# A third shared sequence moved behind the expert blocks, the choice begun earlier, and loops written out

### Which function is being tuned?

```python
x = x + _layernorm(attn(_layernorm(x)))
x = x + _layernorm(ffn0(_layernorm(x)))      # the change acts here
x = x + _layernorm(ssm(_layernorm(x)))       # and on the head of this
x = x + _layernorm(ffn1(_layernorm(x)))

def ffn0(t):
    scores = softmax(t @ gate_w.T)
    weights, indices = top_k(scores, 2)
    y = 0
    for e in range(16):
        w_e = sum(where(indices == e, weights, 0.0), axis=-1)
        y = y + swiglu(t, w1[e], w3[e], w2[e]) * w_e[:, None]
    return y + swiglu(t, sw1, sw3, sw2)      # the shared expert, 352 wide
```

### What does the change do?

The shared expert is computed for 13 sequences ahead of the blocks, where it was 14. The choice, the ranks and the scatters are yielded earlier in that stage. There are 79 blocks, where there were 80. Normalising, turning, up products and two of the three gated products of the first late sequence are issued with the last block. A third late sequence is spread over the end of the tail's head and its first period. The scaling of `w_out` and the making of `neg_a` stand at the end of the shared stage, ahead of the blocks. The hardware loops of attention and tail are replaced by the same steps written out.

```diff
-SLOTS = 80
+SLOTS = 79
+FILLED = 80
-CHOICE = {(0, 0): (0,), (0, 1): (1, 2, 3), (0, 2): (4, 5, 6, 7), (1, 2): (8, 9), (2, 0): (10,), (2, 2): (11, 12), (3, 0): (13,),
+CHOICE = {(0, 0): (0,), (0, 1): (1, 2, 3), (0, 2): (4, 5, 6, 7), (1, 1): (8,), (1, 2): (9, 10), (2, 1): (11, 12), (2, 2): (13,),
           (4, 0): (14,)}
-RANKS = {(1, 1): 0, (2, 1): 1}
-SCATTERS_FROM = 3
+RANKS = {(1, 1): 0, (2, 0): 1}
+SCATTERS_FROM = 2
-EARLY = 14
+EARLY = 13
 def shared_steps(chunks):
-    places = chunks * (EARLY - SCATTERS_FROM - 1)
+    places = chunks * (EARLY - SCATTERS_FROM) - 3
...
-            place = chunks * (t - SCATTERS_FROM) + c + 1
+            place = chunks * (t - SCATTERS_FROM) + c - 1
...
+def block_steps():
+    for b in (0, 1):
+        yield "fetch", b
+    yield "turn_x", 0
+    yield "up", 0
+    for b in range(SLOTS):
...
+        if b == SLOTS - 1:
+            yield "late_norm", b
+        if b > 0:
+            yield "down", b - 1
+        yield "turn", b
...
+    yield "late_turn", SLOTS - 1
+    yield "down", SLOTS - 1
+    yield "late_up", SLOTS - 1
...
+        if what == "late_up":
+            for c in range(m.shared_chunks):
+                if c == m.shared_chunks - 1:
+                    pe.wait_ge(m.by_ready, SLOTS)
+                late_step("l_up", EARLY, EARLY % 2, c)
...
     def head(self):
-        a, b = range(EARLY, B)
+        a, b, c = range(EARLY, B)
         yield "c_fetch", 0, 0, 0
-        for what, t, i in (("l_norm", a, 0), ("l_turn", a, 0), ("l_up", a, 0), ("c_sum", 0, 0), ("l_up", a, 1), ("c_sum", 0, 1),
-                           ("l_up", a, 2), ("l_h", a, 0), ("c_norm", 0, 0), ("l_h", a, 1), ("c_fetch", 1, 0),
-                           ("experts", 0, 0), ("norm", 0, 0), ("l_h", a, 2), ("l_norm", b, 0), ("norm", 0, 1),
+        for what, t, i in (("l_h", a, 2), ("l_norm", b, 0), ("c_sum", 0, 0), ("c_sum", 0, 1),
+                           ("c_norm", 0, 0), ("c_fetch", 1, 0), ("experts", 0, 0), ("norm", 0, 0), ("norm", 0, 1),
...
-                           ("silu", 0, 0), ("decay_in", 0, 0), ("l_down", b, 0), ("c_sum", 1, 0), ("c_sum", 1, 1),
+                           ("silu", 0, 0), ("decay_in", 0, 0), ("l_down", b, 0), ("l_norm", c, 0), ("l_turn", c, 0), ("c_sum", 1, 0), ("c_sum", 1, 1),
                            ("c_norm", 1, 0), ("turn_c", 0, 0), ("turn_c", 0, 1),
-                           ("norm", 1, 0), ("norm", 1, 1), ("turn_x", 1, 0), ("xdt", 0, 0)):
+                           ("norm", 1, 0), ("norm", 1, 1), ("turn_x", 1, 0), ("xdt", 0, 0), ("l_up", c, 0)):
             yield what, t, t % 2, i
-        yield from self.period(0, 0)
+        late = {("scan", 0, 0): (("l_h", 0),), ("feat", 1, 0): (("l_up", 1),), ("weight", 0, 1): (("l_h", 1),),
+                ("feat", 1, 1): (("l_up", 2),), ("weight", 0, 3): (("l_h", 2), ("l_down", 0))}
+        for what, t, par, i in self.period(0, 0):
+            yield what, t, par, i
+            for step, n in late.get((what, t, i), ()):
+                yield step, c, c % 2, n
...
-    go_through(m, dve, step, chain, 2 * (8 + 2 + 9 + 4 + 2 + 3 + 2 + 6 + E + 2))
+    go_all(m, step)
```

More of the change, by code:

```diff
@@ L34, in __init__ @@
     def __init__(self, eng, sem):
-        self.eng, self.sem, self.count, self.turns = eng, sem, 0, 0
+        self.eng, self.sem, self.count = eng, sem, 0
     def link(self, ins):
@@ L39, in link @@
         self.count += 1
-        self.eng.wait_ge(self.sem, self.count + self.turns)
+        self.eng.wait_ge(self.sem, self.count)
 def own_wait(k, eng):
@@ L62, in go_all @@
             step(*s)
[L63 to L80, removed]
     for s in layer.rest():
@@ L430, in shared_steps @@
     assert tile == TILES
[L433 to L441, removed]
+def block_steps():
[4 more added lines that the diff above has]
+    for b in range(SLOTS):
+        if b + 1 < SLOTS:
+            yield "turn_x", b + 1
+        if b + 2 < SLOTS:
+            yield "fetch", b + 2
+        if b == SLOTS - 1:
[3 more added lines that the diff above has]
+        yield "turn", b
+        if b + 1 < SLOTS:
+            yield "up", b + 1
+    yield "late_turn", SLOTS - 1
+    yield "down", SLOTS - 1
+    yield "late_up", SLOTS - 1
 class SparseMoe:
@@ L462, in __init__ @@
         self.ups = EARLY * self.shared_chunks
-        self.blocks = Steps(SLOTS, block_tile, ("fetch0", "fetch1", "turn_x", "up"), ("down",), 4, ROWS)
         self.zeroed = k.sem("moe0_zeroed")
@@ L535, in wait_finished @@
     def wait_finished(self, eng):
-        for kept in self.kept:
-            eng.wait_ge(kept, self.SCATTERED + 16 * SLOTS // RESULTS)
+        for r, kept in enumerate(self.kept):
+            eng.wait_ge(kept, self.SCATTERED + 16 * ((SLOTS - r + RESULTS - 1) // RESULTS))
         for par, stored in enumerate(self.stored):
@@ L593, in sparse_tensor, with load_expert, block @@
     pe.wait_ge(m.table_ready, 1)
[L597 to L609, removed]
+    experts, late_step = {}, late_tensor(k, k.late, pe)
+    def load_expert(b):
+        experts[b] = pe.value_load(m.table[0:1, b:b + 1], min_val=0, max_val=E - 1)
+    for b in (0, 1):
+        load_expert(b)
+    def block(what, b):
+        par, row = b % 2, b % ROWS
         if what == "turn_x":
@@ L615, in block @@
         if what == "up":
-            expert = expert_of(b, 1)
             pe.wait_ge(m.xT_ready, EARLY + b + 1)
@@ L621, in block @@
                 last = nc.tensor.matmul(k.bank[:, 2 + par, 0:2 * inter], m.xT[:, par, c, :],
-                                        cols(m.w_up[:, c, :], expert, 2 * inter), start=(c == 0), stop=(c == KD - 1))
+                                        cols(m.w_up[:, c, :], experts[b], 2 * inter), start=(c == 0), stop=(c == KD - 1))
             last.then_inc(m.up_full, 1)
-            if begun(b):
-                expert_of(b - 1, 0)
-            place[0] += 1
         if what == "turn":
@@ L635, in block @@
         if what == "down":
-            expert = expert_of(b, -1)
             pe.wait_ge(m.hT_ready, b + 1)
@@ L642, in block @@
                 last = nc.tensor.matmul(k.bank[:, 6 + par, 0:D], m.hT[0:m.half, par, c, :],
-                                        w_down[0:m.half, bass.ds(expert * 2 * D + c * D, D)],
+                                        w_down[0:m.half, bass.ds(experts[b] * 2 * D + c * D, D)],
                                         start=(c == 0), stop=(c == 1))
             last.then_inc(m.y_full, 1)
-            if not isinstance(b, int) or b + 2 < SLOTS:
-                expert_of(b + 2, 1)
-    go_all(m.blocks, block)
+            if b + 2 < SLOTS:
+                load_expert(b + 2)
+        if what == "late_turn":
+            pe.wait_ge(m.by_ready, SLOTS - 1)
+            late_step("l_turn", EARLY, EARLY % 2, 0)
+        if what == "late_up":
[3 more added lines that the diff above has]
+                late_step("l_up", EARLY, EARLY % 2, c)
+    for what, b in block_steps():
+        block(what, b)
 def sparse_scalar(k, m, act):
     nc, inter = k.nc, m.inter
+    late_step = late_scalar(k, k.late, act)
     _, exponentials = choice_of(k, m, None, range(SEQ_TILES * CHOSEN, TILES), 1, m.late_score,
@@ L676, in shared, with block @@
             exponentials()
+            act.wait_ge(k.ssm.log_ready, 1)
+            nc.scalar.activation(k.ssm.pos_a[:], k.ssm.a_lim[:], ACT.Exp).then_inc(k.ssm.log_ready, 1)
     for what in shared_steps(m.shared_chunks):
         shared(*what)
-    def block(what, b, row):
-        par = row % 2 if row is not None else None
+    def block(what, b):
+        par, row = b % 2, b % ROWS
         if what == "turn_x":
@@ L760, in normalise @@
         return normalised(k, to, t)
+    ssm, late_step = k.ssm, late_vector(k, k.late, dve)
+    dve.wait_ge(ssm.loaded, ssm.LOADS)
+    v.tensor_scalar(ssm.a_lim[:], ssm.a_log[:], 88.0, None, ALU.min).then_inc(ssm.log_ready, 1)
     count = m.count.rearrange("p (e t) -> p e t", e=E)
@@ L829, in sparse_vector, with block @@
         shared(*what)
-    seen = [0]
-    def block(what, b, row):
-        par = row % 2 if row is not None else None
+    for f in range(FT):
+        last = v.tensor_scalar(ssm.w_out[:, f, :], ssm.w_out[:, f, :], ssm.norm_w[:, f:f + 1], None, ALU.mult)
+    last.then_inc(ssm.w_out_ready, 1)
+    dve.wait_ge(ssm.log_ready, 2)
+    link(v.tensor_scalar(ssm.neg_a[:], ssm.pos_a[:], -1.0, None, ALU.mult))
+    def block(what, b):
+        par, row = b % 2, b % ROWS
         if what == "up":
-            r = seen[0] % RESULTS
-            seen[0] += 1
+            r = b % RESULTS
             dve.wait_ge(m.silu_ready, m.ups + b + 1)
@@ L847, in block @@
             dve.wait_ge(m.y_full, EARLY + b + 1)
-            r = (seen[0] - (1 if isinstance(b, int) and b == SLOTS - 1 else 2)) % RESULTS
-            v.tensor_copy(m.result[:, r, :], k.bank[:, 6 + par, 0:D]).then_inc(m.by_ready, 1)
-    go_all(m.blocks, block)
+            v.tensor_copy(m.result[:, b % RESULTS, :], k.bank[:, 6 + par, 0:D]).then_inc(m.by_ready, 1)
```

(60 more changed lines are left out.)

### What does the profiler show before the change?

How to read it: one execution, slowest core, us unless ns; L and a number is a source line. 1 busy time by engine, 2 the same in 40 slices (tenths; PEclk the granted TensorE clock), 3 DMA queues, 4 the chain that set the end, 5 groups by cost and what they waited for, 6 DMA issues and landing times.

```text
span 1866.6 us, 32573 instructions
## 1 busy us (share of the span) xinstructions
PE 1790.9 (96%) x10023; PEld 1413.0 (76%) x10024; DVE 1271.5 (68%) x3640; ACT 778.1 (42%) x1579; POOL 452.2 (24%) x678
## 2 busy tenths in 40 slices
PE   8999999989989997769999999999999999999998
PEld 5566666578867775558888888888888888888887
DVE  5787777467523334677787787878878778877843
ACT  2676777632233333444334334333433433443221
POOL 2455555515734443011001001100100100110000
PEclk9999999999999998879999999999999999999999
DMA  9920000002333332520220121022022112202210
GB/s 355 215 44 1 0 0 1 1 6 99 133 99 106 105 108 83 214 85 1 92 85 30 68 91 58 33 91 86 6 90 85 44 52 91 85 6 74 69 52 12
DMA packets 92160, 138.17 MB, mean 74 GB/s; under 512 B 18564, under 2 KB 76164, under 8 KB 91524
## 3 DMA queue, kind: packets, MB, share of 16 engines
q1 hardware_dynamic: 85124, 117.83, 20.0%
q0 software_dynamic: 6912, 18.92, 2.9%
HBM read 98.51 MB, written 38.22 MB: 73 GB/s over the span
## 4 chain that ended last, share of the span: by engine, by line
PE 44%; issue 39%; DVE 9%; POOL 4%; ACT 2%; DMA 1%; DVEq 0%; POOLq 0%; SPq 0%; ACTq 0%
PE bank L621 5%; PE bank L194 5%; PE bank L642 4%; PE bank L1343 4%; PE bank L570 3%; PE bank L203 2%; PE bank L1406 2%; PE bank L1301 2%; PE bank L1349 2%; PE bank L1331 2%; PE bank L581 2%; PE bank L1434 1%; PE bank L632 1%; PE bank L550 1%; PE bank L1413 1%
## 5 line engine op out<-in xcount | busy, mean ns | idle before, releaser
L194 PE MATMUL bank<-moe_xT,up_w 128*128 128x256 f32 x2304 | 546.1, 380 | 0.0
L194 PEld LDWEIGHTS bank<-moe_xT,up_w 128*128 128x128 f32 x2304 | 439.0, 191 | 59.9
L237 ACT ACTIVATE moe_silu<-bank 128x256 f32<-128x256 f32 x288 | 110.6, 384 | 567.1 <-PE bank L194 567.1
L203 PE MATMUL bank<-down_w,moe_hT 128*128 128x256 f32 x1152 | 302.5, 385 | 3.5 <-ACT moe_y L240 2.1
L203 PEld LDWEIGHTS bank<-down_w,moe_hT 128*128 128x128 f32 x1152 | 207.2, 190 | 35.3 <-issue 6.6
L1597 DVE TENSOR_REDUCE tops<-bank 128x4 f32<-128x1024 f32 (+1 forms) x96 | 117.5, 1224 | 56.6 <-PE bank L1343 54.4
L1496 ACT ACTIVATE probs<-bank 128x1024 f32<-128x1024 f32 x96 | 98.7, 1028 | 81.0 <-PE bank L1349 81.0
L336 POOL TENSOR_TENSOR moe_prstd<-moe_pmv,minus_half 128x2 f32<-128x2 f32 x16 | 12.2, 761 | 456.4 <-DVE moe_pmv L314 456.4
L304 DVE TENSOR_TENSOR moe_hT<-moe_silu,bank 128x256 f32<-128x256 f32 x256 | 107.7, 421 | 8.8
L303 DVE TENSOR_TENSOR moe_silu<-moe_silu,up_w 128x256 f32<-128x256 f32 x192 | 81.1, 422 | 44.7 <-ACT moe_silu L237 39.2
L1343 PE MATMUL bank<-kT,qT 16*128 16x256 f32 (+1 forms) x1024 | 110.6, 342 | 0.0
(11 more groups left out here) (312 smaller groups left out, 3298.3 us busy)
## 6 DMA issues: line engine op xcount, KB each, us to landing
up_w<-comb_rows SPq DMA_DIRECT2D x32, 768.0 KB, 5.5
m<-decay_rows SPq DMA_DIRECT2D x16, 1024.0 KB, 5.2
comb_got<-results SPq DMA_DIRECT2D x16, 768.0 KB, 7.7
moe_rows<-sorted_in SPq DMA_DIRECT2D x80, 128.5 KB, 2.1
sorted_in<-zero SPq DMA_DIRECT2D x10, 1024.0 KB, 10.4
down_w<-comb_rows SPq DMA_DIRECT2D x16, 512.0 KB, 8.3
up_w<-in_up SPq DMA_DIRECT2D x2, 3168.0 KB, 15.9
up_w<-in_up SPq DMA_DIRECT2D x2, 2304.0 KB, 12.4
```

Of the source, the lines that this page charges most:

```text
L194: last = mm(k.bank[:, UP_BANK + i % 3, half * S:(half + 1) * S], m.w_up[:, c, at + half * m.inter:at + (half + 1) * m.inter], m.xT[:, par, ...
L203: last = mm(k.bank[:, SUM_BANK, j * D:(j + 1) * D], m.hT[:, i % 3, j * P:(j + 1) * P], m.w_down[:, m.expert(i), :], start=(i == 0 and j == ...
L237: nc.scalar.activation(m.silu[:, i % 3, :], k.bank[:, UP_BANK + i % 3, 0:S], ACT.Silu).then_inc(m.silu_ready, 1)
```

### How long did it take before?

| what | before |
|---|---|
| median of 3 runs | 1866.9 us (1865.74 to 1873.28) |
| profiled execution, its time and its span | 1868.38 us, 1866.6 us |
| TensorE busy | 1790.9 us (96%) |
| VectorE busy | 1271.5 us (68%) |
| ScalarE busy | 778.1 us (42%) |
| GpSimd busy | 452.2 us (24%) |

### What was predicted before the run?

It took GpSimd's scatters, TensorE in the expert blocks and a chain of waits in the tail's head as bounds in turn; 5 + 2.5 + 4.5 + 2 - 3 = 11 us gained gave 1856 us, range 1845 to 1865.

### Faster or slower?

The edit saved 0.89% of the run time.

The changed kernel takes 1854.27 us, the median of 5 runs (1850.09 to 1857.81), against 1871.37 us (5 runs, 1865.74 to 1873.34) for the kernel before. The ratio is 0.9911, with an interval of 0.9891 to 0.9931: about 16.6 us faster by the ratio (12.9 to 20.4). The two profiled executions lie 14.3 us apart.

A forecast was written before the change was run, and what follows sets the result against it.

The forecast's parts named there:

- the written-out loops: Attention and tail: writing out the hardware loops is worth little, about 2 us, since TensorE is nearly full inside them.
- the jump back: Tail, rival in the VectorE-alone run: TensorE's loop or a back branch costs; period stays 66.17 us. No chance given.
- Shared stage: Stage before the blocks: it ends sooner only by what the scatters begin sooner, about one step; 5 us gained.
- The block: Expert blocks, TensorE at 2.49 us each: leaving out the 80th block saves 2.5 us.
- Early begin of the first late sequence: Last blocks: up products run in the wait for the last stored rows; 4.5 us gained of 8.13, clock being low.
- The third late sequence: Head of the tail: its 8.2 us fall mostly into TensorE's idle time, but ahead of chain work; 3 us lost.
- The way to the other side: Third sequence costs its 8.2 us twice at low clock, scatters gain nothing: about 1872 us; chance of slower 0.06.

### Why was the prediction right, and which of its steps failed?

The forecast of 1856 us held (1854.27 us measured, 0.9% faster), but its sum came out right with terms that were not, and the agreement is partly luck. It set 11 us of gain against a time before of 1866.9 us from three runs; with two more runs that time is 1871.37 us, and the gain is 16.6 us (12.9 to 20.4).

- **The main cause is the written-out loops, which the prediction set at 2 us.** With the loops put back in the changed kernel, 0.42% of the 0.89% remained: they carry 8.8 us, roughly. Written out alone in the kernel before, they gave 6.9 us (3.9 to 10.1), and in the traces 9.4: the tail's 16 sequences fell from 956.4 to 949.9 us, attention's first 14 from 271.3 to 268.4. The step that failed was to take the loops as worth little because TensorE is nearly full inside them. In one period of the tail (one sequence of the second mixture) TensorE's records show 65.94 us busy of 66.18 with the loop and all of 65.60 without: 0.24 us idle, where 0.58 us were lost. The price was read only by comparing one period with another.
- **In the tail it is VectorE's loop that costs.** With the tail's loop written out on VectorE alone the tail took 950.7 us, 5.7 of the 6.7 us. Where VectorE has many small operations in a row, its gated product came 1.98 us after the up product with the loop, 1.56 without, and TensorE waited. Which of its instructions is slow (an address or a count made from the loop's register) was not separated, and attention's 2.9 us were not tried engine by engine.
- **Rival: the jump back.** It comes once in a turn of two sequences. In the tail all 12 looped periods lost alike, 66.16 to 66.18 us against 65.60 to 65.62, at the same place inside the period in both halves of a turn. So the jump is not what the tail paid. The Trainium skill, "Runtime: NRT & Kernel Launch", section "Instruction fetch mechanics", says that a taken branch out of the fetched window stalls the fetch of instructions; the tail's trace shows no such loss once a turn. In attention most of the loss does fall once a turn (sequences after about 21.2 and 21.8 us in turn, against 21.09 written out), so there the jump stays possible.
- **Shared stage: 5 us forecast, 6.0 measured.** The prediction said that with a sequence taken out the stage ends sooner only by what the scatters begin sooner. That step failed in part. With the sequence out and the choice at its old places the last scatter started no earlier after attention than before (126.8 against 126.6 us), yet the first block came 2.9 us sooner, since before the change the last shared sequence set the end of the stage. The earlier choice brings the other 3.1 us, which the prediction had as 5, and only with the sequence out: with 14 sequences kept in the stage and the choice early, the first block came 134.2 us after attention, against 134.3 before.
- **The block: 2.5 us forecast, 2.0 for the blocks' stretch,** in which steps of the first late sequence also stand. From the first block's product to the fetch of the combined rows (the blocks' stored results, read back for the state-space layer) the kernel before took 207.2 us, the changed one 205.2, and 204.5 with these steps put back behind the blocks.
- **Early begin of the first late sequence: 4.5 us forecast, nothing shown.** With its steps put back behind the blocks, the kernel took 1853.42 us against 1854.27. The transposes behind the fetch of the combined rows came 2.4 us earlier with the early begin, but at a granted clock of 0.50 they and the eight products that follow (3.78 us instead of 1.93) gave that back. The prediction allowed for the clock, and counted on keeping about half of 8.13 us where nothing was kept.
- **What the head did gain** up to the state-space layer's last input product came another way: before, that product stood 27.3 us after the fetch, in the kernel without the early begin 23.9. The changed kernel does the scaling of `w_out` (2.11 us) and the exponential with its table load (1.28 us) ahead of the blocks; before, they stood between the landing of the rows and the late sequence's products, which now start 3.0 us after the fetch, where they started after 5.3. The prediction gave this no term. It was not tried alone, so this cause is argued from the traces.
- **The third late sequence: 3 us forecast as a loss, 4.3 measured, and more where the clock fell.** The stretch of the first scans took 13.1 us in every trace without it, 17.4 in two with it and 19.1 and 20.5 in two more, where its down product ran at a granted clock of 0.62 and 0.50 instead of 1.00. Up to the first scans the head gained 3.5 us, in them it lost 4.3, behind them it gained 1.5, which leaves 0.6 us for the head as a whole.
- **The way to the other side** was priced at about 1872 us. By the prediction's own terms (nothing for the scatters, 2.5 + 4.5 + 2 gained, twice 8.2 lost) it is about 1874.

The terms of the two traces sum to 0.7 + 2.8 - 4.5 + 6.0 + 2.0 + 0.6 + 6.7 = 14.3 us. The negative one, in attention's last two sequences, is no part of the change (see the last section); the gain by the timed runs is 16.6 us.

### What carries over to other kernels?

Price a hardware loop by laying one period beside the same period written out, engine by engine: an engine far from full on average (VectorE at 68%) can be late at one dense spot of each period, and it pays for the loop there. When work is taken out of a stage with two limits, move both: here the sequence alone paid 2.9 us of 6.0, and the earlier choice alone nothing. Work begun earlier is gone from the wait behind which it stood; here it had run while TensorE's clock was low, and without it the products that follow did (3.78 us for eight, not 1.93), so count those at the lower clock.

### What did the runs show of the hardware that was not expected?

In attention's last sequences, whose steps are the same in the changed kernel and in the kernel before with its loops written out, TensorE's granted clock fell in some executions and not in others, though TensorE was busy before and after. The windows of the changed kernel:

```profile
347.00:357.00 10.00, 9.24 (x59) 5.17 (x58) 5.67 (x21) 5.91 (x11) 7.21 (x15) 1.00 0.00 1
357.00:371.00 14.00, 14.00 (x46) 4.75 (x44) 1.17 (x6) 6.04 (x9) 4.38 (x7) 0.51 0.00 1
```

and of the kernel before with the loops written out:

```profile
347.00:357.00 10.00, 9.61 (x61) 5.24 (x57) 5.79 (x20) 5.74 (x11) 6.70 (x13) 1.00 0.00 1
357.00:371.00 14.00, 13.37 (x75) 6.60 (x76) 3.90 (x18) 7.67 (x11) 6.54 (x12) 1.00 0.00 1
```

0.51 is the level of 1.2 GHz for nearly the whole stretch; 46 products start in it, against 75 at 2.4 GHz. From the 14th to the 16th sequence the changed kernel took 34.0 us, the one with the loops written out 28.0 (357.2 to 385.2), the kernel before 29.5. It is not the written-out attention: with only VectorE's loop in the tail written out, and attention as before, it was 34.0 us too. So one execution can be 6 us longer than another for a reason that no part of the change touches, which is more than most of the terms above. So single profiles are compared here stretch by stretch. The head varies too: its steps are the same with the choice at its old places and, up to the first looped turn, with the loops put back, yet from the first block's product to the first copy these two took 379.2 and 381.0 us, the changed kernel 377.0. Of these 2.2 and 4.0 us, 1.7 and 3.0 lie in the stretch of the first scans, where the third late sequence's 12 down products took 4.5 and 5.5 us at a granted clock of 0.62 and 0.50, instead of 2.86 at 1.00. What makes the clock fall at these places in one execution and not in the next stays open.
